# Ordering changes at four places in a cross-attention and mixture-of-experts kernel: first context loads, batch 1's keys, the last batch's PSUM banks, the first gather

## What was changed

Four places are touched. The first context (2 MB) is loaded in four transfers of two tiles each, with a semaphore each, and each pair of tiles is transposed after its own. VectorE evacuates batch 1's queries and keys inside the last softmax step of batch 0, ahead of that tile's statistics, where it did so at the end of the step. In the last batch the products of tiles 0 and 1 also alternate between the banks psM and psE as those of tiles 2 to 7 do, the wait on the residual is one tile looser, and for all its tiles the gate logits go between the matmuls of the second half instead of behind its first twelve. SyncE loads the first gather's index before it waits for the weights and loads the chunk of expert 1 that stood ahead of it; ScalarE evacuates the first transposed rows and loads the biases before it issues three weight chunks.

```diff
@@ -228,6 +228,7 @@
         s_x1 = [sem(f"x1_in{t}") for t in range(2)]
         s_xr = [sem(f"xr_in{t}") for t in range(2)]
         s_ctx = sem("ctx_in")
+        s_ctx0 = [sem(f"first_ctx_in{pair}") for pair in range(NT // 2)]
         s_past = sem("waits_passed")
         s_small = sem("small_in")
         s_const = sem("consts")
@@ -354,9 +355,13 @@
 
             return b1 is not None and b2 is not None and lagged(b2, s, 1) is not None and (s >= 2 or more is not False)
 
-        def product_of(s, b1):
-
-            return psE if b1 is None and s % 2 else psM
+        def product_alone(s, b1, more):
+
+            return b1 is None or s < 2 and more is False
+
+        def product_of(s, b1, more):
+
+            return psE if product_alone(s, b1, more) and s % 2 else psM
 
         @block.sync
         def _(sp):
@@ -370,9 +375,14 @@
             def load_ctx(b):
                 sp.dma_start(cx[:], ctx_in[at(nc, b, B - 1)].rearrange("o (t p) c -> p (o t) c", p=P)).then_inc(s_ctx, 16)
 
+            def load_first_ctx(pair):
+                rows = ctx_in[0, pair * 2 * P:(pair + 1) * 2 * P, :]
+                sp.dma_start(cx[:, 2 * pair:2 * pair + 2, :], rows.rearrange("(t p) c -> p t c", p=P)).then_inc(s_ctx0[pair], 16)
+
             sp.dma_start(wqk_in[:, 0, :], g["Wq"]).then_inc(s_wqk, 16)
             sp.dma_start(wqk_in[:, 1, :], g["Wk"]).then_inc(s_wqk, 16)
-            load_ctx(0)
+            for pair in range(NT // 2):
+                load_first_ctx(pair)
             sp.dma_start(gate_in, g["gate_w"]).then_inc(s_small, 16)
             sp.dma_start(bqk[:, 0:1], g["bq"].rearrange("(d o) -> d o", o=1)).then_inc(s_small, 16)
             sp.dma_start(bqk[:, 1:2], g["bk"].rearrange("(d o) -> d o", o=1)).then_inc(s_small, 16)
@@ -445,7 +455,7 @@
                     if s < NT - 2 or b1 is not None:
                         alone(sp, s_x2out[s % 2], per(8 * NT, b2, 16 * (s // 2 + 1)), s_past)
                         load_x(xr, s_xr, batch(b2 if s < NT - 2 else following(b2)), (s + 2) % NT)
-                    if b1 is None:
+                    if b1 is None and s < NT - 1:
                         sp.wait_ge(s_wlo, s - 1)
                         g["load_chunk"](sp, 0, s - 2 + RING)
 
@@ -455,6 +465,8 @@
             for t in range(2):
                 sp.wait_ge(s_slotout[t], 16 * TOPK * (B * NT // 2))
             sp.dma_start(g["idxg"][:], slots[0:P, :]).then_inc(g["s_idxg"], 16)
+            sp.wait_ge(s_wlo, NT - 2)
+            g["load_chunk"](sp, 0, NT - 3 + RING)
             for t in range(2):
                 sp.wait_ge(s_x2out[t], 16 * B * NT // 2)
 
@@ -626,8 +638,10 @@
 
             def context(bk, pair):
 
-                if pair == 0:
-                    alone(pe, s_ctx, per(16, bk, 16), s_past)
+                if first(bk):
+                    pe.wait_ge(s_ctx0[pair], 16)
+                elif pair == 0:
+                    pe.wait_ge(s_ctx, per(16, bk, 0))
                 ps = first_pairs[pair] if first(bk) else psT
                 for t in range(2):
                     for c in range(KC):
@@ -749,27 +763,31 @@
 
                 if b2 is not None and s < NT:
 
-                    if b1 is None and s > 2:
+                    if product_alone(s, b1, more) and s > 0:
                         pe.wait_ge(s_exp, B * NT)
                         pe.wait_ge(s_x2, tile(b2, s - 1))
                     elif s > 0 or not first(b2):
                         pe.wait_ge(s_x2, tile(b2, s))
                     inputs_landed(b2, s, 0)
-                    product(product_of(s, b1), b2, s, 0, range(KH))
+                    product(product_of(s, b1, more), b2, s, 0, range(KH))
                     inputs_landed(b2, s, 1)
                 if late:
                     bt, n = late
                     pe.wait_ge(s_xs2, tile(bt, n + 1))
                     transpose_words(xs2, s_x2T)
+                def logits_beside(m):
+                    if m == 4:
+                        pe.wait_ge(s_x2Tev, tile(bt, n + 1))
+                        if n >= 1 or not first(bt):
+                            pe.wait_ge(s_lgev, tile(bt, n))
+                    if 4 <= m < 4 + KH:
+                        logits_block(m - 4)
+
                 if b2 is not None and s < NT:
-                    product(product_of(s, b1), b2, s, 1, range(KH // 2))
-                if late:
-
-                    pe.wait_ge(s_x2Tev, tile(bt, n + 1))
-                    if n >= 1 or not first(bt):
-                        pe.wait_ge(s_lgev, tile(bt, n))
-                    for k in range(KH):
-                        logits_block(k)
+                    product(product_of(s, b1, more), b2, s, 1, range(KH // 2), logits_beside if late else None)
+                elif late:
+                    for m in range(4, 4 + KH):
+                        logits_beside(m)
                 if b1 is not None and b2 is None:
                     if s == 0:
                         pe.wait_ge(s_wTev, 2)
@@ -782,7 +800,7 @@
                         pe.wait_ge(s_cTev, per(NT // 2, following(b1), NT // 4 * (n % 2 + 1)))
                         one_quarter(following(b1), n)
                 if b2 is not None and s < NT:
-                    product(product_of(s, b1), b2, s, 1, range(KH // 2, KH)).then_inc(s_xm, 1)
+                    product(product_of(s, b1, more), b2, s, 1, range(KH // 2, KH)).then_inc(s_xm, 1)
                 if b1 is not None:
                     if b2 is not None:
                         guarded(pe, own, next_energies)
@@ -861,6 +879,8 @@
                     dve.tensor_scalar(nmx[:, 0:1], mx[:, 0:1], -1.0, None, ALU.mult).then_inc(s_nmx, 1)
                     if b2 is None and s > 0:
                         lo_parts(s - 1)
+                    if b2 is None and s == NT - 1:
+                        queries_and_keys(following(b1))
                     if b2 is not None and s > 0:
                         second_norm(*late)
                     dve.wait_ge(s_x1[s % 2], per(8 * NT, b1, 16 * (s // 2 + 1)))
@@ -933,7 +953,7 @@
                 if b2 is not None and s < NT:
                     dve.wait_ge(s_xr[s % 2], per(8 * NT, b2, 16 * (s // 2 + 1)))
                     dve.wait_ge(s_xm, tile(b2, s + 1))
-                    dve.scalar_tensor_tensor(out=xr[:, s % 2, :], in0=product_of(s, b1)[:], scalar=1.0 / (S_ROWS * S_PROB),
+                    dve.scalar_tensor_tensor(out=xr[:, s % 2, :], in0=product_of(s, b1, more)[:], scalar=1.0 / (S_ROWS * S_PROB),
                                              in1=xr[:, s % 2, :], op0=ALU.mult, op1=ALU.add).then_inc(s_x2, 1)
                     alone(dve, s_x2, tile(b2, s + 1), s_past)
                     statistics(1, xr[:, s % 2, :], tile(b2, s))
@@ -941,7 +961,7 @@
                         second_norm(b2, s)
                     if b1 is None and s >= 3:
                         g["cut_lo"](dve, 0, 0, s - 3)
-                if b1 is not None and s == NT - 1:
+                if b1 is not None and b2 is not None and s == NT - 1:
                     guarded(dve, more, lambda: queries_and_keys(following(b1)))
 
             schedule(dve, step, lambda: queries_and_keys((0, 0)))
@@ -1177,10 +1197,10 @@
                 act.activation(y[:], psY[:], ACT.Copy, scale=idxs[:, 2:3].bitcast(F32)).then_inc(s_y0, 1)
 
             act.sem_inc(s_y0, 1)
+            evac_x(0)
+            load_bias(act, 0, 0)
             for c in range(RING, NCHUNK):
                 load_chunk(act, 1, c)
-            load_bias(act, 0, 0)
-            evac_x(0)
 
             def step(i, e, par, t0, j, more, later, prev_guard):
                 def loads():
```

## What the kernel has to compute

```python
# x (4,1024,1024), ctx (4,1024,512), 32 experts, top 4, I = 512; all float32
q = einsum('bnc,dc->bnd', ctx, Wq) + bq          # D = 128
k = einsum('bnc,dc->bnd', ctx, Wk) + bk
a = softmax(einsum('bnd,bmd->bnm', q, k))
x = x + einsum('bln,bmn->blm', layernorm(x), a)
h = layernorm(x)
idx, w = top4(h @ gate_w.T + gate_b); w = softmax(w)
g = minimum(h[idx] @ w_gate[e] + b_gate[e], 7)
u = clip(h[idx] @ w_up[e] + b_up[e], -7, 7)
y = ((u + 1) * g * sigmoid(1.702 * g)) @ w_down[e] + b_down[e]
out = x + sum over the 4 experts of w * y
```

## Where the time went without the edit

| what | value |
| --- | --- |
| time, median of 3 runs | 3029.32 us (3028.07 to 3030.02) |
| the profiled execution | 3032.38 us, its span 3030.6 us |
| granted TensorE clock, mean | 0.986 |
| TensorE busy (matmul) | 2927.8 us, 97% |
| VectorE, ScalarE, GpSimd busy | 56%, 39%, 19% |
| attention and routing | to about 640 us |
| first matmul of the experts | 659.86 us |

### One profiled run, no edit

One profiled execution on the slowest core, in us unless ns is written; L12 is line 12 of the kernel. 1 busy time (PEld: TensorE's weight loads), 2 busy tenths in 40 slices (PEclk: granted clock), 3 DMA queues, 4 the chain that ended last, 5 costly groups with the idle time before them and its releaser, 6 DMA issues.

```text
span 3030.6 us, 44774 instructions
## 1 busy us (share of the span) xinstructions
PE 2927.8 (97%) x14948; PEld 1507.3 (50%) x14949; DVE 1702.7 (56%) x2536; ACT 1191.3 (39%) x1221; POOL 564.5 (19%) x502
## 2 busy tenths in 40 slices
PE   6899999959999999999999999999999999999997
PEld 3455555535544444554554545445544554455453
DVE  5787887644535555555554555655555654553532
ACT  3343333223423434444343444434444443442421
POOL 1132333321111111111111111111111111111111
PEclk8999999979999999999999999999999999999999
DMA  7977766654645555666654656675655555564433
GB/s 218 221 209 181 181 178 167 193 173 137 196 127 166 158 161 154 173 184 196 194 143 129 206 164 176 193 213 161 166 164 157 170 161 158 168 186 125 83 63 63
DMA packets 343540, 501.37 MB, mean 165 GB/s; under 512 B 190881, under 2 KB 190881, under 8 KB 343234
## 3 DMA queue, kind: packets, MB, share of 16 engines
q0 software_dynamic: 45856, 152.33, 22.9%
q10 hardware_dynamic: 94576, 225.46, 21.2%
q1 hardware_dynamic: 203058, 122.94, 15.9%
HBM read 354.64 MB, written 112.46 MB: 154 GB/s over the span
## 4 chain that ended last, share of the span: by engine, by line
PE 77%; DMA 0%; ACTq 0%; issue 0%; ACT 0%; POOL 0%; DVE 0%; SPq 0%; POOLq 0%
PE psY L1327 24%; PE psG L1305 22%; PE psU L1305 22%; PE psX L1311 4%; PE psG L1363 3%; PE psA L1318 2%; DMA acc<-y,idxs 0%; DMA idxs<-slots 0%; ACTq L1064 0%; ACT xT L1166 0%; ACTq L1092 0%; POOL acc L1157 0%; PE psU L1364 0%; DVE y L1246 0%; ACT y L1177 0%
## 5 line engine op out<-in xcount | busy, mean ns | idle before, releaser
L1327 PE MATMUL psY<-W,aT 128*128 128x512 f16 x3456 | 769.5, 379 | 1.4 <-ACT aT L1170 1.4
L1305 PE MATMUL psG<-W,xT 128*128 128x512 f16 x3072 | 686.2, 380 | 6.9 <-ACT xT L1166 5.6
L1305 PE MATMUL psU<-W,xT 128*128 128x512 f16 x3072 | 684.0, 379 | 0.0
L1327 PEld LDWEIGHTS psY<-W,aT 128*128 128x128 f16 x3456 | 337.4, 98 | 377.6 <-ACT aT L1170 1.7
L1305 PEld LDWEIGHTS psG<-W,xT 128*128 128x128 f16 x3072 | 299.4, 98 | 373.9 <-issue 14.0
L1305 PEld LDWEIGHTS psU<-W,xT 128*128 128x128 f16 x3072 | 300.1, 98 | 334.4
L1133 POOL DMA_INDIRECT acc<-y,idxs x143 | 225.6, 1578 | 1056.2 <-DVE y L1246 1012.6
L1246 DVE SCALAR_TENSOR_TENSOR y<-bias,idxs,y 128x1024 f32<-128x1024 f32 x143 | 183.7, 1284 | 395.2 <-ACT y L1177 395.2
L676 PE MATMUL psM<-W,XT 128*128 128x512 f16 x1392 | 358.7, 382 | 5.7 <-DVE xr L936 5.7
L1166 ACT ACTIVATE xT<-psX 128x1024 f32<-128x1024 f32 x145 | 148.1, 1022 | 477.6 <-PE psX L1311 451.4
L1177 ACT ACTIVATE y<-psY,idxs 128x1024 f32<-128x1024 f32 x143 | 159.3, 1114 | 444.1 <-DMA idxs<-slots 440.9
(11 more groups left out here) (168 smaller groups left out, 2595.8 us busy)
## 6 DMA issues: line engine op xcount, KB each, us to landing
stage_more<-in_L_ffn_w_down ACTq DMA_DIRECT2D x62, 1024.0 KB, 9.6
stage<-in_L_ffn_w_gate ACTq DMA_DIRECT2D x60, 1024.0 KB, 7.0
stage_more<-in_L_ffn_w_up ACTq DMA_DIRECT2D x31, 1024.0 KB, 5.6
stage<-in_L_ffn_w_up ACTq DMA_DIRECT2D x30, 1024.0 KB, 12.5
stage<-in_x SPq DMA_DIRECT2D x32, 512.0 KB, 5.6
xr<-in_x SPq DMA_DIRECT2D x32, 512.0 KB, 4.9
acc<-xr SPq DMA_DIRECT2D x32, 512.0 KB, 3.8
xn_tab<-x2h SPq DMA_DIRECT2D x32, 512.0 KB, 3.0
```

The lines of the kernel that those rows point to most:

```text
L1305: op = pe.matmul(ps[:], xT[:, k, :, a], weights(par, c, offset + k * I, I), start=k == 0 and n == 0, stop=k == KH - 1 and n == 2)
L1327: op = pe.matmul(psY[:, h * HALF:(h + 1) * HALF], aT[:, k, :, a], weights(par, c, 2 * KH * I + k * H + h * HALF, HALF), start=k == 0 and n ...
```

## Expected

TensorE, 97% busy, was taken to bound the kernel, with only its waits to win and the experts' 2,370 us unchanged. The terms 3 + 0.5 + 3.5 + 7 = 14 us gave 3015.5 us, 8 times in 10 between 3009.5 and 3022.0.

## On the chip

About level: a run takes 0.37% less time than it did.

The changed kernel takes 3018.12 us (median of 6 runs, 3016.02 to 3021.18) against 3029.24 us (6 runs, 3026.34 to 3032.59): 11.1 us less, ratio 0.9963, 95% interval 0.9952 to 0.9974. The profiled execution took 3017.04 us with a span of 3015.2 us, 15.4 us less than the span before; the granted clock is 0.988 (0.986).

What follows compares the result with a forecast made beforehand.

Steps and rivals of the forecast that it cites:

- The first context: Start of the kernel: with four transfers three pairs are done while the last lands; up to 4 us go, taken as 3 us.
- Batch 1's keys: Batch 0 to 1: energies start some 5 us sooner, but most becomes a wait for batch 0's last DMA transpose; 0.5 us gained.
- The last batch: Last batch: two waits of 1.03 us go, and logits between matmuls give perhaps 0.2 us on each of eight tiles; 3.5 us.
- The first gather: Start of the experts: earlier index gives some 4 us, and the 2.9 us delay of ScalarE's evacuation goes too; 7 us gained.
- The other side: Last transposes queue behind the next context load, chunk collides with gather: about 5 us left, 3024.5 us; within 0.2%: 0.07.

## Afterwards

### Why the prediction was nearly right, and which terms were off

The forecast was a gain of 14 us, to 3015.5 us with a range of 3009.5 to 3022.0 us; measured were 3018.12 us from 3029.24 us. The direction and the size of the sum were right, one of its four terms had the wrong sign and the others were off by 0.4 to 3 us, partly against each other, so that the sum is nearer than its terms is luck. The main cause of the measured outcome is two of them: the earlier start of the experts' part (6.6 us between the routing's last stage and the experts' first matmul) and the context's four transfers (5.9 us at the first query matmul, which arrive in full at the experts). Their sum in the two profiled executions is 12.6 of 15.4 us. The 15.4 us shrink to 11.1 us between the medians, as the profiled execution of the kernel before lay 3.1 us above its median and the other 1.1 us below.

1. **The first context: mechanism right, size wrong.** It was put at 3 us, 4 us at most, because the last pair was thought to land no earlier than the single transfer (14.45 us), and because the lower clock was thought to take a part back. In the changed kernel the fourth pair was transposed from 13.21 us on, without a wait for its load, and the sixteen matmuls behind took 7.13 us with and without the change. With the single transfer put back alone, the first query matmul came at 21.00 us instead of 15.57 us, the experts' start 5.5 us later, and the kernel took 3021.98 us, 3.9 us more than with the change. Why the fourth transfer landed earlier than the single one was not tried.

2. **Batch 1's keys: the wait was foreseen, its price was not.** The prediction said that some 5 us of earlier energies would turn into a wait for the last DMA transpose of batch 0 and leave 0.5 us. They turned into a wait of 7.40 us on TensorE, and behind it the lower clock: 24 matmuls took 7.41 us, where the 24 ahead of the wait took 5.34 us. The two traces give -0.8 us for the whole stage and -1.5 us from the energies of batch 0's last tile on; with the late evacuation put back alone it took 1.9 us less from there on and the kernel 3015.40 us. The transfer that TensorE waits for is issued behind another: the next context's 2 MB go out 3.4 us ahead of the transpose. With the load moved behind the transposes, the wait fell to 2.34 us, the stage took 7.1 us less and the kernel 3010.48 us; with that and the late keys, 3015.06 us. So this part of the change was a good idea in the wrong order of the queue. The Trainium skill, page "DMA: Bandwidth & Descriptors", section "Queues, rings and completion order", says that one issuing engine's transfers share a ring on each DMA engine, whose descriptors are consumed in ring order; the traces agree, with 7.97 us for the transpose's issue behind the load and 3.27 us ahead of it. With both orders on one queue only, they do not tell the ring's order from the sharing of the DMA engines.

3. **The last batch: one part right, one mis-sized.** The two waits on VectorE's evacuation of psM went as forecast: from the end of one product to the end of the next, tiles 1 and 2 take 13.24 us each instead of 14.51 us, 2.5 us in all. The logits between the matmuls were put at 0.2 us a tile, 1.6 us in all; tiles 3 to 6 take 13.24 us instead of 13.30 us, 0.06 us each. Between matmuls a pair of logit matmuls adds 0.14 us, 1.1 us for the eight pairs of a tile, which took 1.71 us behind one another; but TensorE now waits 0.25 us and more for the evacuated rows. The stage gave 2.7 us, not 3.5 us. The last tiles and the routing behind them took as long as before.

4. **The first gather: right in size, by three terms of which one was missing.** It was put at 4 us for the index, which lay behind a 1 MB chunk in SyncE's queue, plus 2.9 us for ScalarE, which issued loads ahead of its first evacuation. The gather is issued 5.3 us sooner after the routing. But the 1 MB chunk that stood ahead of the index now runs beside the gather, which takes 5.9 us to the transposes where it took 4.4 us. With the chunk put ahead of the index alone, 3.3 us of this were lost; with ScalarE's loads put ahead of the evacuation alone, the second tile came 2.6 us later. The kernels took 3019.54 us and 3019.58 us, both within the runs' spread of the changed kernel's 3018.12 us, so these two parts rest on the traces. In the traces of before and after, 6.6 us are gained at the first matmul and 7.2 us at the second tile's (37.0 and 29.8 us after the routing's matmul on psE). The 0.6 us between the two are the first 24 gate matmuls, which start at the lower clock and take 7.45 us before and 6.86 us after.

5. **The other side.** The strongest way to a result within 0.2% was said to be the last transposes behind the next context's load and the chunk colliding with the gather, with 5 us left. Both exist, and together cost 3.4 us (1.9 and 1.5 us), not the 9 us that would have left only 5 us. The last transpose did not come to stand behind the load through the delayed statistics, though: it stood there before (load issued at 95.03 us, transpose at 96.73 us), and the wait for the keys, now gone, had hidden it.

### What to carry to other kernels

Before you remove a wait, ask what its consumer waits for next, and look at what stands in the queue ahead of that: here taking away a wait of 6.3 us gained 4.3 us with one 2 MB load behind the transposes in SyncE's queue, and lost 1.9 us with it ahead of them. Small transfers on which a stage's start hangs (an index, a first pair of rows) go ahead of bulk loads, even when what they start is then slowed by the bulk load: here 4.9 us gained, 1.5 us given back. A long first load is cut so that work starts under it; here 5.4 us at the head of the kernel arrived at the experts in full.

### What the runs showed of the hardware that was not expected

A wait costs more than its length when the clock falls in it. The windows of the changed kernel and of the one with the context load behind the transposes, start and end in us, then busy time and instructions of each engine, granted clock, DMA share and GB/s:

```profile
93.00:98.00 5.00, 1.16 (x6) 0.31 (x4) 4.25 (x10) 3.16 (x4) 0.55 (x1) 1.00 1.04 401
98.00:103.00 5.00, 1.44 (x4) 0.58 (x5) 1.64 (x2) 0.23 (x1) 0.00 (x0) 0.60 1.19 213
103.00:108.00 5.00, 5.00 (x19) 1.92 (x17) 0.00 (x0) 0.00 (x0) 0.00 (x0) 0.72 1.11 225
```

```profile
93.00:98.00 5.00, 2.66 (x14) 1.03 (x12) 4.25 (x11) 3.39 (x4) 0.55 (x1) 1.00 1.01 193
98.00:103.00 5.00, 5.00 (x21) 2.27 (x20) 2.54 (x3) 0.00 (x0) 0.00 (x0) 1.00 0.96 237
```

After a wait of 7.40 us the mean granted clock is 0.60 and then 0.72 (0.5 is the level of 1.2 GHz, 1.0 that of 2.4 GHz); after one of 2.34 us it stays at 1.00.

The same short waits cost the clock in one trace and not in another. Two of the changed kernels differ only in the last batch and behind it (expert 1's chunk ahead of the index; ScalarE's loads ahead of the evacuation). In batch 0, 0.04 us apart and behind the same wait, the same four matmuls read:

```profile
34.59 2.97 PE L619 MATMUL psE<-stage 128*128 128x512 f32 x4 [2.80 <-ACT stage L548]
```

```profile
34.55 1.98 PE L621 MATMUL psE<-stage 128*128 128x512 f32 x4 [2.80 <-ACT stage L550]
```

From 34 to 38 us the granted clock is 0.68 in the first and 1.00 in the second, and the first takes 63.49 us from the first query matmul to the energies of batch 0's last tile, the second 61.65 us. The Trainium skill, page "TensorE: Matmul & The Clock Gate", section "What's actually happening", says that the same kernel measures different numbers of matmuls at the lower clock, by where the clock gate stands at the kernel's start; these rows agree, with 2.97 and 1.98 us for the same instructions.

At the start of the last batch all kernels wait 1.3 us for VectorE's mask and 0.5 us more, and then run the same 24 matmuls. The timeline of the changed kernel and then of the one with the keys late:

```profile
500.48 0.41 PE L745 MATMUL psQ<-mask,before 128*128 128x32 f32 x2 [1.30 <-DVE mask L951]
...
501.61 7.04 PE L690 MATMUL psM<-W,XT 128*128 128x512 f16 x24 [0.50 <-issue]
```

```profile
496.69 0.41 PE L745 MATMUL psQ<-mask,before 128*128 128x32 f32 x2 [1.30 <-DVE mask L949]
...
497.82 5.35 PE L690 MATMUL psM<-W,XT 128*128 128x512 f16 x24 [0.50 <-DVE xr L954]
```

The windows show a granted clock of 0.69 and of 1.00 over these matmuls, and the first takes 1.7 us longer after the same waits. It is the long form in six of the eight traces, that of before among them, and the short one in the two changed kernels with the late keys; with one trace of each kernel, chance and an effect of the keys cannot be told apart there. Between kernels whose code is the same there, the lengths of the other tiles of batches 1 to 3 agree within 0.1 us, but for the very last one in one trace (13.25 instead of 13.66 us). That such places make up the runs' spread of several microseconds is likely but not shown, as only one run of each kernel has a trace; a part of 2 us is better read from stages on which the change acts than from the median of a few runs.
